# Making the node one-hots of layer 0's sums on GpSimd in place of VectorE

## What was changed

GpSimd makes the one-hots, one 128x128 comparison per step, with the node numbers as a per-partition scalar. Since the loop is a hardware loop, VectorE copies 8 columns of node numbers (for four pairs) into a small double buffer `here` at fixed addresses, and GpSimd reads them from there. The additions now lag 6 pairs behind the newest in VectorE's order, where they lagged 2. A branch for several heads, which this kernel never takes, goes. Matmuls, loads, multiplications and additions are the same.

```diff
--- before.py
+++ after.py
@@ -1566,6 +1566,8 @@
     with Stage(nc, name) as st:
         pay = st.sb("pay", [P, PAIRS, 2, F])
         hot = st.sb("hot", [P, PAIRS, 2, P])
+        here = st.sb("here", [P, 2, 8])
+        s_here, s_held = st.sem("here"), st.sem("held")
         sum_odd = st.sb("sum_odd", [P, TILES * F])
         sums = (c.sum[:].rearrange("p t f -> p (t f)"), sum_odd[:])
         p_sum = [st.ps(f"sum{i}", [P, 4 * P]) for i in range(BANKS)]
@@ -1584,27 +1586,30 @@
                              payload[bass.ds(q, 1), :, :].rearrange("o p f -> (o p) f")).then_inc(s_pay[k], 16)
             skewed(sp, [(0, load)], 0)
 
-        if H == 1:
-            @block.scalar
-            def _(act):
-                def weigh(it, k):
-                    q = it * PAIRS + k
-                    act.wait_ge(s_pay[k], 16 * it + 16)
-                    for j in range(2):
-                        ins = nc.scalar.activation(pay[:, k, j, :], pay[:, k, j, :], ACT.Relu if messages else ACT.Copy,
-                                                   scale=c.score[:, bass.ds(2 * q + j, 1)])
-                    ins.then_inc(s_weighted, 1)
-                skewed(act, [(0, weigh)], 0)
-        else:
-            @block.gpsimd
-            def _(pool):
-                def weigh(it, k):
-                    q = it * PAIRS + k
-                    pool.wait_ge(s_pay[k], 16 * it + 16)
-                    of = pay[:, k, :, :].rearrange("p j (h f) -> p (j h) f", h=H)
-                    nc.gpsimd.tensor_tensor(of, of, c.score[:, bass.ds(2 * q * H, 2 * H)].unsqueeze(2)
-                                            .to_broadcast([P, 2 * H, F // H]), ALU.mult).then_inc(s_weighted, 1)
-                skewed(pool, [(0, weigh)], 0)
+        @block.scalar
+        def _(act):
+            def weigh(it, k):
+                q = it * PAIRS + k
+                act.wait_ge(s_pay[k], 16 * it + 16)
+                for j in range(2):
+                    ins = nc.scalar.activation(pay[:, k, j, :], pay[:, k, j, :], ACT.Relu if messages else ACT.Copy,
+                                               scale=c.score[:, bass.ds(2 * q + j, 1)])
+                ins.then_inc(s_weighted, 1)
+            skewed(act, [(0, weigh)], 0)
+
+        @block.gpsimd
+        def _(pool):
+            def one_hot(it, k):
+                q = it * PAIRS + k
+                if k % 4 == 0:
+                    pool.wait_ge(s_here, 2 * it + k // 4 + 1)
+                need(pool, s_mm, q - PAIRS + 1)
+                pool.sem_inc(s_held, 1)
+                for j in range(2):
+                    ins = nc.gpsimd.tensor_scalar(hot[:, k, j, :], c.node_row[:], here[:, k // 4, k % 4 * 2 + j:k % 4 * 2 + j + 1],
+                                                  None, ALU.is_equal)
+                ins.then_inc(s_hot, 1)
+            skewed(pool, [(0, one_hot)], 0)
 
         @block.tensor
         def _(pe):
@@ -1627,15 +1632,6 @@
             dve.wait_ge(s_zero, 2)
             tile = []
 
-            def one_hot(it, k):
-                q = it * PAIRS + k
-                if k % 2 == 0:
-                    need(dve, s_mm, q - PAIRS + 2)
-                    nc.vector.tensor_tensor(hot[:, k:k + 2, :, :].rearrange("p k j n -> p (k j) n"),
-                                            c.node_row[:].unsqueeze(1).to_broadcast([P, 4, P]),
-                                            c.local[:, bass.ds(2 * q, 4)].unsqueeze(2).to_broadcast([P, 4, P]),
-                                            ALU.is_equal).then_inc(s_hot, 2)
-
             def accumulate(it, k):
 
                 q = it * PAIRS + k
@@ -1647,7 +1643,13 @@
                     to = sums[j][:, bass.ds(tile[k % 2 * 2 + j], F)]
                     nc.vector.tensor_tensor(to, to, p_sum[(2 * k + j) % BANKS][:, 0:F], ALU.add).then_inc(s_sum[j], 1)
 
-            skewed(dve, [(0, one_hot), (2, accumulate)], 2)
+            def next_rows(it, k):
+                if k % 4 == 0:
+                    need(dve, s_hot, it * PAIRS + k - 4)
+                    nc.vector.tensor_copy(here[:, k // 4, :],
+                                          c.local[:, bass.ds(it * UNROLL + 2 * k, 8)]).then_inc(s_here, 1)
+
+            skewed(dve, [(0, next_rows), (6, accumulate)], 6)
             for j in range(2):
                 dve.wait_ge(s_sum[j], ITERS * PAIRS)
             nc.vector.tensor_tensor(sums[0], sums[0], sums[1], ALU.add)
```

## The program it belongs to

```python
h = jax.nn.relu(feats @ msg_w1 + msg_b1)
...
w = jnp.exp(gate - seg_max[receivers])
denom = jax.ops.segment_sum(w, receivers, num_segments=n)
attn = w / denom[receivers]
aggr = jax.ops.segment_sum(attn[:, None] * msgs, receivers, num_segments=n)
```

## Baseline

| what | value |
|---|---|
| median of 3 runs | 2406.8 us |
| the profiled execution, time / span | 2406.22 us / 2404.3 us |
| span of the matmuls of these sums | 825.5 to 1034.8 us |
| 900 to 940 us: VectorE busy | 39.47 us, 102 instructions |
| 900 to 940 us: TensorE matmul busy | 38.35 us, 162 records |
| 900 to 940 us: ScalarE busy | 33.89 us, 80 instructions |
| 900 to 940 us: GpSimd busy | 0.00 us |
| 900 to 940 us: granted TensorE clock | 1.00 |
| 900 to 940 us: DMA share, rate | 0.86, 263 GB/s |

### One profiled run, no edit

The page is one execution under the profiler, slowest core; times in us unless marked ns, Lnnn a source line. Parts: engine busy times, 40 slices in busy tenths (PEclk is TensorE's granted clock), DMA queues, the critical chain, the costliest instruction groups (busy, mean ns, idle before and its releaser), DMA issues. The chain is left out here.

```text
span 2404.3 us, 55569 instructions
## 1 busy us (share of the span) xinstructions
PE 1754.1 (73%) x11122; PEld 1420.1 (59%) x11123; DVE 1522.0 (63%) x4702; ACT 952.1 (40%) x2663; POOL 1281.1 (53%) x1385
## 2 busy tenths in 40 slices
PE   1106999999999599987756666677765676777773
PEld 1002888888888377766245555566633565666662
DVE  3715455555555699942657777777755777777675
ACT  0223333333333388833334334344433434334342
POOL 1321777777777000010177777777615777777770
PEclk9558999999999799999756787755566656555555
DMA  2222999999999388810155555555304444444441
GB/s 67 117 117 80 257 271 265 270 266 267 273 269 270 113 265 263 265 36 0 60 168 145 145 143 145 142 144 144 104 29 126 132 132 133 131 129 132 132 124 43
DMA packets 272133, 379.49 MB, mean 158 GB/s; under 512 B 101813, under 2 KB 171913, under 8 KB 270921
## 3 DMA queue, kind: packets, MB, share of 16 engines
q0 software_dynamic: 59904, 165.79, 25.7%
q1 hardware_dynamic: 180191, 146.56, 22.6%
q10 hardware_dynamic: 31929, 65.99, 7.3%
HBM read 287.34 MB, written 90.74 MB: 157 GB/s over the span
## 5 line engine op out<-in xcount | busy, mean ns | idle before, releaser
L1252 POOL DMA_INDIRECT edge_got<-gather_dram,edge_index x832 | 806.8, 970 | 290.8 <-issue 222.8
L1315 PE MATMUL edge_sum<-edge_got,edge_sum_hot 128*128 128x136 f32 (+1 forms) x1664 | 451.3, 420 | 245.5 <-DVE edge_got L1434 194.2
L1315 PEld LDWEIGHTS edge_sum<-edge_got,edge_sum_hot 128*128 128x128 f32 x1664 | 360.5, 298 | 288.8 <-issue 272.0
L1016 POOL DMA_INDIRECT score_got<-gather_dram,score_index x416 | 394.1, 947 | 170.6 <-issue 103.5
L1273 PE MATMUL edge_dst<-sums_table,edge_pick_hot 128*128 x2496 | 337.2, 291 | 81.9 <-DVE edge_prod L1376 61.6
L1273 PEld LDWEIGHTS edge_dst<-sums_table,edge_pick_hot 128*128 128x128 bf16 x2496 | 275.2, 133 | 133.0 <-issue 100.2
L1124 DVE TENSOR_TENSOR score_got<-score_dst,score_got 128x512 f32<-128x512 f32 x208 | 144.0, 692 | 261.7 <-PE score_dst L1049 249.0
L1376 DVE TENSOR_TENSOR edge_prod<-edge_dst,edge_got 128x512 f32<-128x512 f32 x208 | 143.6, 690 | 236.0 <-DMA edge_got<-gather_dram,edge_index 217.9
L1346 ACT ACTIVATE edge_away<-keep_node_row,keep_neg_local 128x128 f32<-128x128 f32 x832 | 265.1, 390 | 0.0
L1333 ACT ACTIVATE edge_weight_row<-edge_diff 128x128 f32<-128x128 f32 (+1 forms) x52 | 16.1, 309 | 581.1 <-DVE edge_diff L1423 581.1
L1075 PE MATMUL score_gate<-first_wg,score_hid_t 128*128 128x128 f32 x1664 | 236.9, 285 | 0.7 <-ACT score_hid_t L1097 0.7
(11 more groups left out here) (339 smaller groups left out, 2719.5 us busy)
## 6 DMA issues: line engine op xcount, KB each, us to landing
payload_dram<-score_got ACTq DMA_DIRECT2D x208, 257.0 KB
agg_pay<-payload_dram SPq DMA_DIRECT2D x208, 257.0 KB
edge_pick_hot<-hot_dram SPq DMA_DIRECT2D x208, 128.0 KB
score_local<-local_dram SPq DMA_DIRECT2D x104, 128.0 KB
hot_dram<-score_hot SPq DMA_DIRECT2D x104, 128.0 KB
edge_got<-gather_dram,edge_index POOLq DMA_INDIRECT x832
score_attr<-attr_dram SPq DMA_DIRECT2D x416, 24.0 KB
attr_dram<-stack_parts ACTq DMA_DIRECT2D x8, 1171.9 KB
```

The costliest lines, as they stand in the source:

```text
L1016: nc.gpsimd.indirect_dma_start(got[:, k, j, :], None, c.gather_dram[layer][:, :], bass.IndirectOffsetOnAxis(ap=index[:, k // 2, k % 2 * 2 ...
L1252: nc.gpsimd.indirect_dma_start(got[:, k, j, :], None, c.gather_dram[layer][:, :], bass.IndirectOffsetOnAxis(ap=index[:, k // 2 % 6, at:at ...
L1315: last = nc.tensor.matmul(p_sum[k % 4][:, j * F:(j + 1) * F], sum_hot[:, k // 2 % 4, at * P:(at + 1) * P], got[:, k, j, D:W], start=True, ...
```

## On the chip

Run time went up by 1.2%.

The changed kernel took 2435.39 us (median of 4 runs, 2430.21 to 2437.86), against 2406.35 us before (4 runs). The ratio is 1.0119, with a 95% interval of 1.0099 to 1.0139: slower by 29 us. The profiled execution took 2437.86 us, with a span of 2436.1 us.

A forecast was written before the change was run, and what follows sets the result against it. VectorE was taken to bound the layer 0 sums at 0.98 us a pair; at 0.92 us, 208 pairs save 12 to 17 us, less a microsecond or two at the start: 2393 us, range 2385 to 2416 us.

The forecast's parts named there:

- The step that failed: Layer 0 sums, GpSimd: two comparisons a pair take 0.65 to 0.8 us, from a 299 ns copy, and fit below 0.92 us.
- The rival: Layer 0 sums: a GpSimd comparison costs about 550 ns, a pair 1.10 us, kernel near 2431 us; chance of slower 0.20.
- VectorE was relieved as forecast: Layer 0 sums: without one-hots VectorE needs 0.66 us a pair plus a tiny copy per four pairs, no longer the limit.
- The next limit: Layer 0 sums after VectorE: TensorE 0.90 us a pair, transfers 0.85 us, ScalarE 0.85 us; taken as 0.92 us.
- the 263 GB/s of before: Layer 0 sums: if transfers cannot exceed this seen rate, the time stays at 2406 us; chance of within 0.2% 0.14.
- The pace before: Layer 0 sums before the change: VectorE sets 0.98 us a pair, about 205 us for 208 pairs.
- The additions did not disturb GpSimd: Layer 0 sums: assumed that VectorE's additions and GpSimd's work do not disturb each other; no row showed them together.
- The start cost what was forecast: Start of the layer 0 sums: first one-hot waits for a copy, then GpSimd, losing a microsecond or two.

## Review

### Why the prediction was wrong

The forecast was 2393 us, with a range of 2385 to 2416 us, and the kernel took 2435.39 us, slower than the 2406.35 us before it.

- **The main cause is the price of the comparison on GpSimd.** For each one-hot GpSimd compares a 128x128 float32 tile of node numbers with one number per partition (a TENSOR_SCALAR instruction). One takes 0.579 us (205.7 us for 355 of them, without idle time). Two a pair make 1.16 us, where the kernel before needed 0.99 us a pair with everything on VectorE. 416 of them are 241 us, and the stage from first to last matmul took 240.9 us, against 209.6 us before. With a copy of the same size in its place, and all waits and the order kept, the stage took 188.9 us and the kernel 2383.75 us, 0.9923 of the kernel before. In the first 3.6 us of the stage, with VectorE, ScalarE and the transfers idle, the comparisons had the same price.
- **The step that failed** priced two comparisons at 0.65 to 0.8 us, from the 299 ns that a copy of 128x128 is recorded with on GpSimd. A copy and a TENSOR_SCALAR of the same shape don't cost the same there: 0.244 us and 0.579 us of busy time each, in the same place of the same loop. The forecast took one term from another kind of instruction, though the whole sum hung on it. No plain TENSOR_SCALAR of GpSimd stood in the trace of before, so it couldn't give the price, and its other rows gave no warning either. GpSimd's TENSOR_TENSOR took 613 ns for 128x257 and 1703 ns for 125x800 (median lengths); a straight line through both gives some 0.35 us at 128 columns, an estimate that agrees with the 0.65 to 0.8 us a pair. With only other kinds of instruction to go by, the range should have allowed for a dearer one.
- **The rival was right.** The way to the other side that the forecast named, about 550 ns a comparison, 1.10 us a pair and 2431 us, was what happened, at 0.579 us and 1.16 us. No row gave its 550 ns, so that it came so near is in part luck. It was held too unlikely (0.20), and the range ended at 2416 us, below the time that this rival itself gave.
- **VectorE was relieved as forecast, and it was worth nothing here.** From 860 to 1000 us its busy time fell from 138.20 to 101.29 us, and it waits for products. A stage moves at the pace of its slowest engine, and the work had moved to an engine that needs more than VectorE needed for all of it: by the spacing of starts VectorE spent 0.60 us on four one-hots, made in one instruction, and GpSimd spends four times 0.579 us, or 2.3 us, on them.
- **The next limit was estimated well.** The forecast put a pair at 0.90 us on TensorE and took 0.92 us. With GpSimd's work made cheap by the copy, TensorE did 180 and 177 records in two windows of 40 us, 0.89 and 0.90 us a pair. The DMA share rose to 0.92 and 0.94, at 293 and 292 GB/s, so the 263 GB/s of before was not a limit of the transfers. With half of the columns compared, 0.82 us a pair, the stage took 190.1 us against the copy's 188.9 us, and the kernel 2387.59 us. The pace before was put a little too low, at 0.98 us a pair: 209.6 us for 208 pairs are 1.01 us, and the copy's 188.9 us are 0.91 us.
- **The additions did not disturb GpSimd**, as the forecast assumed. With 8 of 257 columns added, the comparison stayed at 0.578 us.
- **The new order cost nothing that can be measured, and the handshake did not set the pace.** Additions that lag 6 pairs in the kernel before gave a ratio of 1.0008 (0.9991 to 1.0024). With the copy, GpSimd waited for VectorE's small copies for 65.4 of 140 us, and still the kernel was faster than before; in the changed kernel it waited for none after the first.
- **The start cost what was forecast, or a little less.** The forecast had a microsecond or two more at the start, for the small copy and the first comparisons. From the end of VectorE's clearing of the sums to the first matmul it took 0.86 us before and 1.70 us after, 0.84 us more.

### What to carry to other kernels

Before work moves to GpSimd, take its price from an instruction of the same kind and size on GpSimd, by the spacing of starts. If the trace has none, another kind of instruction is not a stand-in: let the range reach to the slow side, or time the one instruction first. Multiply by the number in a round and hold it against the round's pace, not against the idle time of the engine: GpSimd was wholly idle in this stage and still couldn't carry the work. In pipelined stages count instructions in a window rather than read busy shares; TensorE's busy share was the same at two paces 16% apart.

### What the runs showed of the hardware that was not expected

GpSimd's TENSOR_SCALAR costs far more than its copy. At 128x128 float32 a COPY takes 0.244 us of busy time and a TENSOR_SCALAR 0.579 us; with a constant as its scalar it takes 0.599 us, with a subtraction 0.581 us, and with 64 columns 0.411 us. VectorE made four such one-hots in 0.60 us, in one instruction of 128x512. The Trainium skill says in its page GPSIMD Engine Reference, Key points, that for elementwise work VectorE is about twice as fast. The runs agree with the direction and show a larger factor here, nearly four, at this small size.

The price goes with the kind of instruction. In the kernel before, GpSimd multiplies the finished sums by one number per partition with a TENSOR_TENSOR whose second operand is broadcast:

```profile
L1755 POOL TENSOR_TENSOR update_mean<-sums_sum,update_inv 128x257 f32 x20 | 12.1, 614 | 39.9 <-PE update_turned L1682 39.9
```

Within a bunch these start 0.57 us apart, so 257 columns of TENSOR_TENSOR cost what 128 columns of TENSOR_SCALAR do. By that row and the 125x800 one (1703 ns), the same one-hots made with a broadcast TENSOR_TENSOR would cost some 0.30 to 0.35 us each, or 0.6 to 0.7 us a pair, and would fit under the 0.89 us of the next limit. That is an estimate; no run made a comparison in that way.

The recorded length of a GpSimd instruction is not its cost. In the changed kernel the comparisons' lengths run from 591 to 851 ns with a median of 724 ns, while starts lie 0.576 to 0.611 us apart over all 416. The Trainium skill, Perfetto Trace Analysis, GPSIMD Engine Instruction, advises to go by the spacing of starts; this trace agrees.

VectorE's small copy of 128x8 stretched beside the comparisons. Here are its times (min/median/max ns) in the changed kernel:

```profile
L1649 DVE COPY agg_here<-keep_local x52: 163/458/648, 824.7 to 1056.9; 128x8 f32 x48, 128x8 f32<-128x8 f32 x4
```

and with GpSimd copying in place of comparing, where GpSimd waits for this copy and so is idle beside it:

```profile
L1648 DVE COPY agg_here<-keep_local x52: 164/166/173, 821.9 to 1004.9; 128x8 f32 x48, 128x8 f32<-128x8 f32 x4
```

In the other kernels in which GpSimd's instructions followed each other without a wait, the stretch was smaller: 298 ns in the median with additions of 8 columns and with the subtraction, and 247 ns, at most 254 ns, with the constant. VectorE's additions, with one operand in PSUM, kept their length beside GpSimd's comparisons (421 ns in the changed kernel, 416 ns before). The Trainium skill, SBUF — State Buffer, Who interferes with whom, says that when a VectorE copy in a mode that takes the port shared with GpSimd is issued second, it waits until GpSimd's instruction is done, and that an instruction with one SBUF input outside these modes doesn't contend. The direction of both sets of lengths agrees with it; no run shows which mode the small copy was in, nor why its stretch differs from kernel to kernel. The stretched copies cost nothing here: the comparisons kept their 0.58 us.
